# Two-layer graph network with a slot-based feed-forward layer: 25 tile buffers in the last stage instead of 4, with 20 tiles kept on chip between its two passes

## The edit

Twenty-five tile buffers are put together from tensors that the last stage no longer uses (the old four, the rings of the sweeps, the second layer's weights, the one-hot matrices and others). In the mixing pass tiles 0 to 19 each have a buffer of their own and tiles 20 to 48 turn over in five. Tiles 0 to 19 stay and are used in the output pass without a load. Tiles 20 to 24 are loaded after the last mixing matmul, and tile t from 25 on when the output of tile t - 25 has been stored. The first eight mixing loads are issued in the last step of the second sweep, ahead of the last store to xnew. At most four loads and at most four stores are in flight. The load of W_up moves from ahead of the mixing loads to behind the last of them.

```diff
--- before.py
+++ after.py
@@ -43,6 +43,7 @@
 LASTS = 4
 TC = T + 1
 QUADS = -(-T // 4)
+KEPT, TURNED, EARLY = 20, 5, 8
 BLOCK = P + SLOTS_PER
 FAR = 16384.0
 LN_EPS, L2_EPS = 1e-5, 1e-6
@@ -387,8 +388,25 @@
         wdown = WT[0][:, :, :].rearrange("p k (n h) -> p k n h", n=EXPERTS)
         wup = ffn[0:HID, 0:EXPERTS * D].rearrange("p (n d) -> p n d", n=EXPERTS)
         cw = ffn[:, EXPERTS * D:EXPERTS * D + T * SLOTS].rearrange("p (t q) -> p t q", t=T)
-        xr = flat[:, 0:4 * D].rearrange("p (b d) -> p b d", b=4)
         dw = flat[:, 4 * D:4 * D + T * SLOTS].rearrange("p (t q) -> p t q", t=T)
+        tail_bufs = ([slot_iota[:, :], before_end[:, :]] + [xstage[:, b, :] for b in range(4)]
+                     + [ynext[:, b, :] for b in range(2)] + [hot[:, b, :, :].rearrange("p c n -> p (c n)") for b in range(2)]
+                     + [WT[1][:, kc, :] for kc in range(KC)] + [xs[:, b, :] for b in range(2)]
+                     + [xsT[:, b, :, :].rearrange("p k n -> p (k n)") for b in range(2)]
+                     + [flat[:, b * D:(b + 1) * D] for b in range(4)]
+                     + [ffn[:, EXPERTS * D + T * SLOTS:(EXPERTS + 1) * D + T * SLOTS]])
+
+        def mix_buf(t):
+
+            return tail_bufs[t if t < KEPT else KEPT + (t - KEPT) % TURNED]
+
+        def out_buf(t):
+
+            return tail_bufs[t % (KEPT + TURNED)]
+
+        def out_load(t):
+
+            return T + t - KEPT
 
         block = ctx.enter_context(nc.Block())
 
@@ -432,6 +450,22 @@
             sp.wait_ge(s["starts_ready"], 1)
             sp.wait_ge(s["zeros_out"], 32)
             counts = over_counters(sp, "sp")
+            def load_tail(n):
+                t = n if n < T else n - T + KEPT
+                if n >= 4:
+                    sp.wait_ge(fx_in[n % 4], 16 * (n // 4))
+                if n < EARLY:
+                    sp.wait_ge(L[1]["stored"][n % 2], 16 * (n // 2 + 1))
+                elif KEPT + TURNED <= n < T:
+                    sp.wait_ge(F["mixed_done"], t - TURNED + 1)
+                elif n >= T and t < KEPT + TURNED:
+                    sp.wait_ge(F["mixed_done"], T)
+                elif n >= T:
+                    freed = t - KEPT - TURNED
+                    sp.wait_ge(f_out[freed % 4], 16 * (freed // 4 + 1))
+                buf = mix_buf(t) if n < T else out_buf(t)
+                sp.dma_start(buf, xnew[t * P:(t + 1) * P, :]).then_inc(fx_in[n % 4], 16)
+
             for l in range(2):
                 S = L[l]
 
@@ -460,6 +494,9 @@
                             sp.wait_ge(S["stored"][b], 16 * (i + (k - 2) // 2 + 1))
                         n = LAST if known and t == T - 1 else P
                         sp.dma_start(xs[0:n, b, :], a["x"][ds(t * P, n), :]).then_inc(S["res_in"][b], 16)
+                    if l == 1 and known and t == T:
+                        for n in range(EARLY):
+                            load_tail(n)
                     if not known or 1 <= t <= T:
                         out, src = (table[1], ynext) if l == 0 else (xnew, xs)
                         sp.wait_ge(S["next_ready"], t)
@@ -477,21 +514,14 @@
 
             for b in range(2):
                 sp.wait_ge(L[1]["stored"][b], done_count(b, 2))
+            for n in range(EARLY, T):
+                if n == KEPT - 4:
+                    sp.wait_ge(L[1]["stats_done"], T)
+                    sp.wait_ge(L[1]["logit_read"], T)
+                load_tail(n)
             sp.dma_start(wup, a["W_up"].rearrange("n h d -> h n d")).then_inc(F["w_in"], 16)
-
-            def load_mix(i, k):
-                t, b = 4 * i + k, k % 4
-                if k >= 4 or not isinstance(i, int):
-                    sp.wait_ge(F["mixed_done"], t - 3)
-                sp.dma_start(xr[:, b, :], xnew[ds(t * P, P), :]).then_inc(fx_in[b], 16)
-            load_sweep(sp, load_mix)
-
-            for t in range(T):
-                if t < 4:
-                    sp.wait_ge(F["mixed_done"], T)
-                else:
-                    sp.wait_ge(f_out[t % 4], 16 * (t // 4))
-                sp.dma_start(xr[:, t % 4, :], xnew[t * P:(t + 1) * P, :]).then_inc(fx_in[t % 4], 16)
+            for n in range(T, out_load(T)):
+                load_tail(n)
             for b in range(4):
                 sp.wait_ge(f_out[b], done_count(b, 4))
 
@@ -727,7 +757,9 @@
             def store_out(t):
                 n = LAST if t == T - 1 else P
                 act.wait_ge(F["out_ready"], t + 1)
-                act.dma_start(a["out"][t * P:t * P + n, :], xr[0:n, t % 4, :]).then_inc(f_out[t % 4], 16)
+                if t >= 4:
+                    act.wait_ge(f_out[t % 4], 16 * (t // 4))
+                act.dma_start(a["out"][t * P:t * P + n, :], out_buf(t)[0:n, :]).then_inc(f_out[t % 4], 16)
 
             def move_c(g):
                 cols = SLOTS * len(range(4 * g, min(4 * g + 4, T)))
@@ -1088,8 +1120,9 @@
                                   ).then_inc(F["y_slots_ready"], 1)
             for t in range(T):
                 dve.wait_ge(F["y_done"], t + 1)
-                dve.wait_ge(fx_in[t % 4], 16 * (t // 4 + 1) + done_count(t % 4, 4))
-                xt = halves(xr[:, t % 4, :])
+                if t >= KEPT:
+                    dve.wait_ge(fx_in[out_load(t) % 4], 16 * (out_load(t) // 4 + 1))
+                xt = halves(out_buf(t))
                 dve.tensor_tensor(xt, accs[t % 3][:, :, 0:H], xt, ALU.add).then_inc(F["out_ready"], 1)
 
 
@@ -1214,17 +1247,14 @@
             pe.matmul(tp[0:SLOTS, 0, 0:1], small[:, 2, 0:SLOTS], ones[:, 0:1], start=True, stop=True
                       ).then_inc(F["sumd_done"], 1)
 
-            def mix_tile(i, k):
-                t, b = 4 * i + k, k % 4
-                n = full(i, k, t)
-                first, last = (isinstance(i, int) and t == 0), (isinstance(i, int) and t == T - 1)
+            for t in range(T):
+                n = LAST if t == T - 1 else P
                 pe.wait_ge(F["w_staged"], t + 1)
-                pe.wait_ge(fx_in[b], 16 * (i + k // 4 + 1))
+                pe.wait_ge(fx_in[t % 4], 16 * (t // 4 + 1))
                 for h in range(2):
-                    m = pe.matmul(mm[0:SLOTS, h, 0:H], w_tile[0:n, b, :],
-                                  xr[0:n, b, h * H:(h + 1) * H], start=first, stop=last)
+                    m = pe.matmul(mm[0:SLOTS, h, 0:H], w_tile[0:n, t % 4, :],
+                                  mix_buf(t)[0:n, h * H:(h + 1) * H], start=t == 0, stop=t == T - 1)
                 m.then_inc(F["mixed_done"], 1)
-            load_sweep(pe, mix_tile)
             pe.wait_ge(F["mix_ready"], 1)
             pe.wait_ge(F["w_in"], 16 * (EXPERTS + 3))
             for kc in range(KC):
```

## What the kernel has to compute

```python
x = x + gnn(layernorm(x))      # gcn_conv, relu, gcn_conv:  D^-1/2 (A + I) D^-1/2 (x W^T) + b
# feed-forward, X = layernorm(x)[None]
Xn = l2_normalize(X, axis=-1)
sp = l2_normalize(slot_params, axis=1) * scale
logits = jnp.einsum('bmd,dnp->bmnp', Xn, sp)
D = jax.nn.softmax(logits, axis=1)                                   # over the 6250 nodes
C = jax.nn.softmax(logits.reshape(b, m, n * p), axis=2).reshape(b, m, n, p)   # over the 32 slots
X_tilde = jnp.einsum('bmd,bmnp->bnpd', Xn, D)                        # mixing pass
H = jax.nn.gelu(jnp.einsum('bnpd,ndh->bnph', X_tilde, W_down) + b_down[None, :, None, :], approximate=False)
Y_tilde = jnp.einsum('bnph,nhd->bnpd', H, W_up) + b_up[None, :, None, :]
x = x + jnp.einsum('bnpd,bmnp->bmd', Y_tilde, C)[0]                  # output pass
```

## Baseline

| | before |
|---|---|
| time, median of 3 runs | 2939.57 us (2939.33 to 2940.09) |
| profiled execution, its own time | 2942.98 us |
| its span | 2941.2 us |
| busy PE / DVE / POOL / ACT in the span | 77% / 59% / 63% / 18% |
| last store to xnew issued | 2671.22 us |
| softmaxes | 2676.0 to 2694.5 us |
| mixing pass | 2694.5 to 2763.6 us |
| feed-forward layer on the slots | 2763.6 to 2799.8 us |
| output pass, to the end | 2799.8 to 2941.2 us |

### Profiler output for the unedited kernel

The page is one execution under the profiler, slowest core; times in us unless marked ns, Lnnn a source line. Parts: engine busy times, 40 slices in busy tenths (PEclk is TensorE's granted clock), DMA queues, the critical chain, the costliest instruction groups (busy, mean ns, idle before and its releaser), DMA issues.

```text
span 2941.2 us, 27897 instructions
## 1 busy us (share of the span) xinstructions
PE 2258.4 (77%) x8202; PEld 1364.5 (46%) x8203; DVE 1734.6 (59%) x2241; ACT 533.3 (18%) x981; POOL 1859.9 (63%) x1854
## 2 busy tenths in 40 slices
PE   6601688888888888888848888888888888887865
PEld 6601355444555554544415555555555555453332
DVE  7714566666666666666536666666666666664033
ACT  6724011111111111111101122111111211112100
POOL 3133777777777777777647777777777777770000
PEclk9999999999989998999969999999999999988988
DMA  7559899999999999999779999999999999995578
GB/s 241 155 193 333 280 319 313 318 314 319 319 324 328 323 317 320 320 314 323 268 239 331 328 339 336 333 340 340 343 339 332 343 337 334 341 338 174 177 245 257
DMA packets 243829, 888.88 MB, mean 302 GB/s; under 512 B 64462, under 2 KB 65246, under 8 KB 243762
## 3 DMA queue, kind: packets, MB, share of 16 engines
q0 software_dynamic: 143808, 666.65, 64.9%
q1 hardware_dynamic: 72616, 180.66, 18.1%
q10 hardware_dynamic: 27360, 41.02, 3.9%
HBM read 843.39 MB, written 82.00 MB: 315 GB/s over the span
## 4 chain that ended last, share of the span: by engine, by line
PE 31%; DMA 29%; POOL 15%; issue 12%; DVE 9%; ACT 2%; ACTq 1%; SPq 0%; DVEq 0%; POOLq 0%
DMA rows<-table_layer,gidx 18%; PE work L1187 15%; POOL rows L589 15%; PE left L1171 11%; DVE acc L959 4%; DMA rows<-xnew 3%; DMA xstage<-in_x 3%; DMA out_x<-rows 2%; PE left L1224 1%; PE fixed L1145 1%; DVE agg L959 1%; DMA table_layer<-xstage 1%; ACTq L646 1%; DMA xs<-in_x 1%; ACT logits L633 1%
## 5 line engine op out<-in xcount | busy, mean ns | idle before, releaser
L589 POOL DMA_INDIRECT rows<-table_layer,gidx x1764 | 1769.2, 1003 | 547.0 <-issue 498.9
L1171 PE MATMUL left<-rows,hot 128*128 128x384 f32 x2352 | 968.0, 541 | 379.2 <-DMA rows<-table_layer,gidx 230.7
L959 DVE TENSOR_TENSOR acc<-acc,rows 128x768 f32<-128x768 f32 x980 | 944.2, 963 | 353.3 <-DMA rows<-table_layer,gidx 336.6
L1187 PE MATMUL work<-WT,aggT 128*128 128x384 f32 x2352 | 848.8, 506 | 1.8 <-ACT aggT L685 1.8
L1171 PEld LDWEIGHTS left<-rows,hot 128*128 128x128 f32 x2352 | 450.1, 204 | 715.0 <-DMA rows<-table_layer,gidx 273.7
L1187 PEld LDWEIGHTS work<-WT,aggT 128*128 128x128 f32 x2352 | 472.8, 201 | 346.5 <-issue 59.6
L697 ACT ACTIVATE xsT<-work 128x768 f32<-128x768 f32 x49 | 39.8, 811 | 802.1 <-PE work L1196 802.1
L691 ACT ACTIVATE ynext<-hid,dinv 128x768 f32<-128x768 f32 x49 | 45.8, 935 | 760.7 <-DVE hid L967 760.7
L896 DVE TENSOR_TENSOR pick_col<-slot_of,fixed 128x6 f32<-128x6 f32 x49 | 7.9, 161 | 292.8 <-PE fixed L1145 292.8
L972 DVE SCALAR_TENSOR_TENSOR xs<-work,dinv,xs 128x768 f32<-128x768 f32 x49 | 49.9, 1018 | 136.7 <-PE work L1187 136.7
L677 ACT ACTIVATE acc<-rows 128x768 f32<-128x768 f32 x98 | 79.4, 810 | 233.4 <-DVE agg L997 182.9
(11 more groups left out here) (253 smaller groups left out, 1416.3 us busy)
## 6 DMA issues: line engine op xcount, KB each, us to landing
self_row<-table_layer SPq DMA_DIRECT2D x98, 384.0 KB, 6.7
rows<-xnew SPq DMA_DIRECT2D x98, 384.0 KB, 4.0
xs<-in_x SPq DMA_DIRECT2D x78, 384.0 KB, 7.0
rows<-table_layer,gidx POOLq DMA_INDIRECT x1764, 5.6
xstage<-in_x SPq DMA_DIRECT2D x61, 384.0 KB, 5.9
table_layer<-ynext SPq DMA_DIRECT2D x49, 384.0 KB, 5.2
xnew<-xs SPq DMA_DIRECT2D x49, 384.0 KB, 5.2
out_x<-rows ACTq DMA_DIRECT2D x48, 384.0 KB, 4.7
```

The source lines that it names most:

```text
L589: pool.indirect_dma_start(rows[:, slot, :], None, table[l][0:ROWS, :], bass.IndirectOffsetOnAxis(ap=gidx[:, k % 2, slot:slot + 1], axis=0) ...
L959: dve.tensor_tensor(acc[:, :, 0:H] if n < OWN - 1 else halves(agg[:, :]), acc[:, :, 0:H], halves(row), ALU.add).then_inc(S["added"], 1)
L1171: m = pe.matmul(left[:, h, 0:H], hot[:, b, c, :], rows[:, slot, h * H:(h + 1) * H], start=c == 0, stop=c == LEFT - 1)
L1187: m = pe.matmul(work[:, h, 0:H], aggT[:, kc, :], WT[l][:, kc, h * H:(h + 1) * H], start=kc == 0, stop=kc == KC - 1)
```

## Measured

New time over old: 0.9828, so faster.

| | before | after |
|---|---|---|
| time, median | 2939.83 us (4 runs, 2939.33 to 2940.28) | 2890.25 us (4 runs, 2883.81 to 2892.66) |
| ratio | | 0.9828, 95% interval 0.9814 to 0.9843 |
| profiled execution, its own time | 2942.98 us | 2888.61 us |
| its span | 2941.2 us | 2886.9 us |

The kernel became faster by 1.7%. The two profiled spans differ by 54.3 us. The stages after the change, by windows of the changed kernel's trace (span of the window, then busy time and count of PE, PEld, DVE, ACT, POOL, then PEclk, DMA share, GB/s): softmaxes, mixing with the wait behind it, the rest of the slots stage, the output pass.

A forecast was written before the change was run, and what follows sets the result against it. Transfers were taken to bound the output pass. With 2670 us ahead unchanged, output 51 us less, mixing 2 to 3 less, W_up up to 2 more and early loads at most 1 gave 2889 us, range 2878 to 2903.

The forecast's parts named there:

- Output pass: Last stage: 25 of 49 loads leave it and the rest decouple from stores; 90 us with fill and drain, 51 us less.
- The rate: Output pass: 261 GB/s over busy share 0.83 gives 314 GB/s at full occupancy, so 91 us for 28.6 MB.
- The second sum of the forecast, by queue: Output pass, from per-MB queue times: 24 loads 33 us, all stores 49 us, together 82 us.
- Mixing: Mixing pass: at 1.35 us a tile when not held up, 49 tiles take 66 us instead of 69.1.
- W_up: End of mixing: requested 6.7 us before it, needs 8.6 us plus latency, wanted 3 us after; up to 2 us more.
- The eight early loads: Last gathered tile: they start when most of its gathers have been issued; cost 1 us at most.
- The forecast's way to a slower kernel: Output pass stays at 141 us, a tile costing 2.9 us; W_up and early loads exposed some 9 us: 2946 us; slower 0.02.

## Afterwards

### Why the prediction was right

**The main cause.** The gain is the end of the lockstep between a store and the load into its buffer in the output pass. Before, four buffers turned over, and each group of four tiles paid for a store (4.8 us), a load (5.0 us) and an add (1.0 us) one after the other; the pass took 141.4 us. With 25 buffers it took 86.3 us, and no load of a tile is left in the chain that ended last. With all 49 tiles loaded again into 25 buffers the pass took 86.8 us and the kernel 2888.98 us, no more than with 20 tiles kept (2890.25). With 20 tiles kept, but the others turning over in four buffers, the pass took 113.5 us and the kernel 2915.03 us. So of the 55.1 us, 27.9 come already with four turning buffers, because 24 tiles lie on chip when the pass begins and never enter the lockstep, and 27.2 come from taking the other 25 tiles out of it, with one load fewer in the pass. No run gives 25 buffers but makes all loads inside the pass. An estimate: the old pass's 36.9 MB (261 GB/s for 141.4 us) would need at least 90 us at the 410 GB/s that the new pass reached. By this such a pass would be at least 4 us slower than the 86.3; how much more is not shown.

**Output pass, forecast 90 us, measured 86.3.** The forecast named the alternation of stores and loads as the bound of the old pass and 49 stores with 24 loads as what remains, and both hold. It counted two effects together, 25 loads fewer on the pass and the decoupling, and did not say which carries it. The runs did: five of these 25 loads were to be moved and 20 saved, but the 20 can equally be moved into the slots stage, where the DMA engines are nearly idle (40 GB/s), without a cost in the kernel's time. What counts is that the buffers are full when the pass begins and that the loads behind them don't wait on a store just issued.

**The rate, forecast 314 GB/s for fully busy engines, measured 410.** This was wrong. The forecast took the new pass as 28.6 MB moved by fully busy engines, 91 us. The 314 came from 261 GB/s divided by a busy share of 0.83, as if the share were the part of the possible rate in use. In the middle of the new pass, where four loads and four stores are in flight, the engines move 410 GB/s at a share of 1.03; the old trace already had 346 GB/s over 3.5 us at 1.02 (2688.0 to 2691.5, mostly tile loads), and the load of W_up in its steady part ran at 227 GB/s with a share of 1.04. So the rate at a full share differs from transfer to transfer.

That the term came out near the truth is luck: at 410 GB/s throughout, 28.6 MB would be 70 us, but this rate lasts for only 36 us. The 22 us ahead of them are paced by PE, at 1.29 us a tile and 294 GB/s, and the 27 us behind them hold PE's last tiles and the landing of the last stores, at 260 GB/s. PE is late with these because the change makes ACT wait for stores in the same program order in which it copies the softmax weights for PE, a cost that the forecast did not name: PE was busy for 27.44 of the middle 36.40 us. What it costs the kernel is not shown, as the DMA engines were fully busy there.

The second sum of the forecast, by queue, said 49 us of engine time for the stores and 33 for the loads; measured were 48.3 (56.0% of 86.3 us) and 24.9 (28.9%), so the loads were over-priced.

The Trainium skill (DMA: Bandwidth & Descriptors, Specifications) gives 435 GB/s as the ceiling of the fabric; the 410 of this window lies just under it. The other figure there, about 358 GB/s as a core's share of the memory, is exceeded here, with one core at work.

**Mixing, forecast 2 to 3 us less, measured 3.4.** With loads always ahead PE runs through, 1.34 us a tile (65.7 us for 49).

**W_up, forecast up to 2 us more, measured 6.2.** This term was mis-sized. The place of the wait was right: W_up is requested 6.3 us before mixing ends and now ends PE's wait behind it. But 8.6 us were taken for W_up and a tile, at 320 GB/s, and W_up takes 15.3 us from issue to landing. In one run with the tile loads behind it held back it took 15.1, so it is not contention with them. The trace before could have said so: with mostly W_up under way its engines moved 206 GB/s at a share of 0.98 (2676.5 to 2688.0). With its request moved ahead of all but the first eight mixing loads, the wait shrank from 9.1 to 3.0 us and the kernel took 2883.19 us (2882.05 to 2884.22; the changed kernel 2883.81 to 2892.66). It is the only stage that became longer with the change.

**The eight early loads, forecast 1 us at most.** From the issue of the last gather to the last tile's left matmul it is 7.2 us, against 6.9 before (2648.87 to 2656.09, and 2650.31 to 2657.20), and the store of the last tile lands in 4.52 us instead of 4.79. They cost nothing clear of noise.

**The sum.** Output 4 us better than forecast and W_up 4 us worse cancel, so it is luck that 2889 met 2890.25 this closely. The forecast's way to a slower kernel, with stores and loads in flight stretching each other until nothing is gained, came true in its first half only: a store in the middle of the pass took 7.5 us instead of 4.8, but it no longer has a load behind it in the chain.

### What to carry to other kernels

When a chain alternates between a store and the load into the same buffer, count the buffers, and the loads that are left inside the pass, before the total bytes: give the pass as many as are needed to fill them in an earlier stage whose DMA engines are idle; whether the data is kept or loaded again there may make no difference. A large weight load is placed by its own measured time to landing, not by the rate of other loads, and moving it behind a stream of small ones shows up at the first matmul that waits for it. A busy share of DMA engines below 1 doesn't say how much more they could move (0.83 at 261 GB/s here, 1.03 at 410): look in the same trace for the highest rate of the same kind of transfer.

### What the runs showed of the hardware

- Loads and stores together reached 410 GB/s for 36 us, at a share of 1.03. It is not their mixture that is fast: while the changed kernel computes the softmaxes, tile loads alone ran at 413 GB/s for 4.2 us (2679.8 to 2684.0, share 1.03) and at 335 GB/s over the whole 18 us (share 0.94). The four-buffer alternation ran at 258 to 261 GB/s, with a share of 0.82 to 0.83.
- The load of W_up, 2304 KB into 96 partitions as rows of 3 KB, took 15.14 us, the first 4 of them shared with two tile loads. Alone it ran at 227 GB/s for 5.4 us with a share of 1.04, then at 95 GB/s for its last 3.7 us with a share of 0.40; the 128-partition tile loads reached 413 GB/s at a share of 1.03. The Trainium skill (SBUF — State Buffer, Door 1: The DMA port swizzle) has 196 GB/s for partitions 0 to 63 and 328 for all 128 with transfers of 1 MiB, since the lower 64 partitions reach only half of the ports. That could bear on 96 partitions; no run here changed their number, or the order of W_up's rows in DRAM, so why this load is slow stays open.
